# Second projection: a GpSimd copy turns each square, and left and right operands are made in turn

### What is the reference?

```python
# --- layer 0 ---
x = x + _L0_conv_ref(_gn(x), ...)          # projection, gating, einsum 'bikc,bjkc->bijc', layernorm
# --- layer 1 ---
def _L1_conv_ref(pair, Wa, ba, Wb, bb):
    left = jnp.einsum('bikd,ed->bike', pair, Wa) + ba
    right = jnp.einsum('bkjd,ed->bkje', pair, Wb) + bb
    upd = jnp.einsum('bikd,bkjd->bijd', left, right)
    return pair + upd
x = x + _L1_conv_ref(_gn(x), ...)
```

### What does the change do?

Only `project1` changes, apart from a block that frees earlier tensors so that the new ones fit in SBUF. A square is now split in 16 units of eight rows, held in a ring of four units. GpSimd copies each unit, high and low half, into `yth` and `ytl`, with columns outermost: it reads a row's values side by side and writes single fp16 values at a pitch of 256 bytes. The batches of `right` load rows of that copy, which are contiguous. Since a copy is whole only when its square is, a round now makes the `left` groups of square q in turn with the `right` groups of square q-1; there are ten rounds, the first with `left` alone and the last with `right` alone. ScalarE may split into a unit of the ring only when GpSimd has copied what was there.

```diff
+    UR = IB // 2
     with ExitStack() as ctx:
         sb = lambda n, s, d: ctx.enter_context(nc.sbuf_tensor("sq_" + n, s, d))
-        XR, SR = 4, 4
-        x = [sb(f"x{k}", [C, IB, 128], F32) for k in range(XR)]
-        yh = [sb(f"yh{k}", [C, 128, 128], F16) for k in range(2)]
-        yl = [sb(f"yl{k}", [C, 128, 128], F16) for k in range(2)]
+        XR, YR, SR = 4, 4, 4
+        x = [sb(f"x{k}", [C, UR, 128], F32) for k in range(XR)]
+        yh = [sb(f"yh{k}", [C, UR, 128], F16) for k in range(YR)]
+        yl = [sb(f"yl{k}", [C, UR, 128], F16) for k in range(YR)]
+        yth = [sb(f"yth{k}", [C, 128, 128], F16) for k in range(2)]
+        ytl = [sb(f"ytl{k}", [C, 128, 128], F16) for k in range(2)]
...
+        def rounds(engine, body):
+            body(0, 0, True, False)
             with engine.Fori(0, (SQUARES - 3) // 2) as i:
-                body(2 * i + 1, 1, True)
-                body(2 * i + 2, 0, True)
-            body(SQUARES - 2, (SQUARES - 2) % 2, True)
-            body(SQUARES - 1, (SQUARES - 1) % 2, False)
+                body(2 * i + 1, 1, True, True)
+                body(2 * i + 2, 0, True, True)
+            body(SQUARES - 2, (SQUARES - 2) % 2, True, True)
+            body(SQUARES - 1, (SQUARES - 1) % 2, True, True)
+            body(SQUARES, SQUARES % 2, False, True)
+        def steps(left, right):
+            return [(g, r) for g in range(G) for r in (False, True) if (right if r else left)]
...
             @block.tensor
             def _(pe):
-                def body(q, k, more):
-                    for g in range(2 * G):
-                        right = g >= G
-                        wh, wl = (p.lbh, p.lbl) if right else (p.lah, p.lal)
-                        if not right:
-                            pe.wait_ge(x_lo, q * (G * B) + B * (g + 1))
+                def body(q, k, left, right):
+                    for s, (g, r) in enumerate(steps(left, right)):
+                        wh, wl = (p.lbh, p.lbl) if r else (p.lah, p.lal)
+                        if r and g == 0:
+                            pe.wait_ge(turned, q * U)
                         for m in range(B):
-                            n = g * B + m
-                            pe.wait_ge(v_lo, q * BATCHES + (n + 1))
+                            n = s * B + m
+                            u = 2 * g + m // 2
+                            if not r and m % 2 == 0:
+                                pe.wait_ge(x_lo, q * U + (u + 1))
+                            pe.wait_ge(v_lo, first_batch(q) + (n + 1))
                             pe.matmul(bank[n % 8][:, :, :].rearrange("p i c -> p (i c)"), lhsT=p.half_ones[:, :],
-                                      rhs=p.kap1[:, 2 * int(right), :], start=True, stop=False)
-                            for u in range(QT):
-                                t = (g % G) * IB + m * QT + u
-                                hi = yh[k][:, :, t] if right else yh[k][:, t, :]
-                                lo = yl[k][:, :, t] if right else yl[k][:, t, :]
-                                dst = spread(n)[:, u, :] if right else bank[n % 8][:, u, :]
+                                      rhs=p.kap1[:, 2 * int(r), :], start=True, stop=False)
+                            for v in range(QT):
+                                if r:
+                                    t = g * IB + m * QT + v
+                                    hi, lo, dst = yth[1 - k][:, t, :], ytl[1 - k][:, t, :], spread(n)[:, v, :]
+                                else:
+                                    t = (m % 2) * QT + v
+                                    hi, lo, dst = yh[u % YR][:, t, :], yl[u % YR][:, t, :], bank[n % 8][:, v, :]
                                 pe.matmul(dst, lhsT=hi, rhs=wh[:, :], start=False, stop=False)
                                 pe.matmul(dst, lhsT=hi, rhs=wl[:, :], start=False, stop=False)
-                                last = pe.matmul(dst, lhsT=lo, rhs=wh[:, :], start=False, stop=(u == QT - 1))
+                                last = pe.matmul(dst, lhsT=lo, rhs=wh[:, :], start=False, stop=(v == QT - 1))
                             last.then_inc(projected, 1)
-                squares(pe, body)
+                rounds(pe, body)
+            @block.gpsimd
+            def _(pool):
+                def turn(q, k, u):
+                    at = slice(u * UR, (u + 1) * UR)
+                    pool.wait_ge(x_hi, q * U + (u + 1))
+                    pool.sem_inc(turning, 1)
+                    pool.tensor_copy(yth[k][:, :, at].rearrange("p j r -> p r j"), yh[u % YR][:, :, :])
+                    pool.wait_ge(x_lo, q * U + (u + 1))
+                    pool.sem_inc(turning, 1)
+                    pool.tensor_copy(ytl[k][:, :, at].rearrange("p j r -> p r j"), yl[u % YR][:, :, :]).then_inc(turned, 1)
+                def body(q, k, left, right):
+                    if left and right:
+                        pool.wait_ge(projected, first_batch(q))
+                    for u in range(U if left else 0):
+                        turn(q, k, u)
+                rounds(pool, body)
             @block.scalar
             def _(act):
                 for k in range(SR):
                     act.sem_inc(stored[k], 16)
-                def split(q, k, g, m):
-                    at = slice(m * QT, (m + 1) * QT)
-                    if m == 0:
-                        act.wait_ge(loaded[g % XR], (q * (G // XR) + (g // XR + 1)) * 16)
-                    act.activation(rows_of(yh[k], g, m), x[g % XR][:, at, :], ACT.Copy,
-                                   scale=p.st1[:, 0:1]).then_inc(x_hi, 1)
-                def body(q, k, more):
-                    for g in range(2 * G):
+                def split(q, u):
+                    act.wait_ge(loaded[u % XR], (q * (U // XR) + (u // XR + 1)) * 16)
+                    if not (isinstance(q, int) and q == 0 and u < YR):
+                        act.wait_ge(turned, q * U + u - (YR - 1))
+                    act.activation(yh[u % YR][:, :, :], x[u % XR][:, :, :], ACT.Copy, scale=p.st1[:, 0:1]).then_inc(x_hi, 1)
+                def split_next(q, g, j):
+                    u = 2 * (g + 1) + j
+                    split(q + u // U, u % U)
+                def body(q, k, left, right):
+                    for s, (g, r) in enumerate(steps(left, right)):
                         for m in range(B):
-                            n = g * B + m
+                            n = s * B + m
                             if m == 0:
-                                act.wait_ge(stored[g % SR], (q * (2 * G // SR) + (g // SR + 1)) * 16)
-                            act.wait_ge(projected, q * BATCHES + (n + 1))
-                            act.activation(half_of(g, 0, m), bank_of(g, n), ACT.Copy).then_inc(v_hi, 1)
-                            if more and m % 2:
-                                split(q + 1, 1 - k, g // 2, (g % 2) * 2 + m // 2)
-                for g in range(G):
-                    for m in range(B):
-                        split(0, 0, g, m)
-                squares(act, body)
+                                act.wait_ge(stored[s % SR], (first_group(q) // SR + (s // SR + 1)) * 16)
+                            act.wait_ge(projected, first_batch(q) + (n + 1))
+                            act.activation(half_of(s, r, 0, m), bank_of(n, r), ACT.Copy).then_inc(v_hi, 1)
+                            if left and m == 1 and not (isinstance(q, int) and q == SQUARES - 1 and g == G - 1):
+                                if right:
+                                    split_next(q, g, int(r))
+                                else:
+                                    split_next(q, g, 0)
+                                    split_next(q, g, 1)
+                split(0, 0)
+                split(0, 1)
+                rounds(act, body)
...
+                def split(q, u):
+                    dve.wait_ge(x_hi, q * U + (u + 1))
+                    dve.scalar_tensor_tensor(out=yl[u % YR][:, :, :], in0=x[u % XR][:, :, :], scalar=p.st1[:, 0:1],
+                                             in1=yh[u % YR][:, :, :], op0=ALU.mult, op1=ALU.subtract).then_inc(x_lo, 1)
...
```

More of the change, by code:

```diff
@@ L1209, in project1 @@
         x_lo = p.sem("sq_x_lo")
+        turning = p.sem("sq_turning")
+        turned = p.sem("sq_turned")
         projected = p.sem("sq_projected")
@@ L1214, in project1, with first_batch, first_group, half_of @@
         B = IB // QT
-        BATCHES = 2 * G * B
+        U = 2 * G
         SQUARES = KT * KT
         LO0 = 8
-        def squares(engine, body):
-            body(0, 0, True)
+        def rounds(engine, body):
+            body(0, 0, True, False)
             with engine.Fori(0, (SQUARES - 3) // 2) as i:
-                body(2 * i + 1, 1, True)
-                body(2 * i + 2, 0, True)
-            body(SQUARES - 2, (SQUARES - 2) % 2, True)
-            body(SQUARES - 1, (SQUARES - 1) % 2, False)
+                body(2 * i + 1, 1, True, True)
[5 more added lines that the diff above has]
```

(90 more changed lines are left out.)

### What does the profiler show before the change?

One profiled execution on the slowest core, in us unless ns is written; L12 is line 12 of the kernel. 1 busy time (PEld: TensorE's weight loads), 2 busy tenths in 40 slices (PEclk: granted clock), 3 DMA queues, 4 the chain that ended last, 5 costly groups with the idle time before them and its releaser, 6 DMA issues. The chain is left out here.

```text
span 4662.2 us, 77329 instructions
## 1 busy us (share of the span) xinstructions
PE 4042.8 (87%) x26789; PEld 2986.0 (64%) x26789; DVE 3058.9 (66%) x4141; ACT 2906.6 (62%) x3737; POOL 1898.5 (41%) x999
## 2 busy tenths in 40 slices
PE   5775999999997999996888888789888997787878
PEld 2443888888886888881222222288877786676766
DVE  6886677777775233337888888799999992222222
ACT  4663777777775555554666767598999883222222
POOL 4653666666664555554777777500000000000000
PEclk9897999999998999995777777799999998898989
DMA  5554688898887999985777777499888887999999
GB/s 202 197 194 180 231 299 296 293 311 307 300 290 241 376 395 394 394 314 210 264 264 267 268 263 277 181 309 269 266 245 245 254 254 280 408 409 408 409 408 351
DMA packets 1104957, 1366.03 MB, mean 293 GB/s; under 512 B 24603, under 2 KB 962901, under 8 KB 1098677
## 3 DMA queue, kind: packets, MB, share of 16 engines
q1 hardware_dynamic: 1104820, 1364.24, 82.5%
HBM read 833.59 MB, written 530.55 MB: 293 GB/s over the span
## 5 line engine op out<-in xcount | busy, mean ns | idle before, releaser
L795 PE MATMUL mix_bank<-mix_pb,mix_pa 128*128 128x384 f16 x2304 | 768.0, 333 | 208.3 <-DMA mix_pa<-a_parts 207.8
L796 PE MATMUL mix_bank<-mix_pb,mix_pa 128*128 128x384 f16 x2304 | 765.9, 332 | 0.0
L797 PE MATMUL mix_bank<-mix_pb,mix_pa 128*128 128x384 f16 x2304 | 765.1, 332 | 0.0
L1342 DVE TENSOR_TENSOR sq_stage<-sqbank,sq_stage 128x512 f16<-128x512 f32 x576 | 669.1, 2657 | 43.8 <-ACT sq_stage L1319 43.1
L626 PE MATMUL zset<-const_rows,pj_rt 128*128 128x256 f16 x2304 | 628.6, 273 | 44.7 <-POOL pj_yl L605 44.7
L1334 DVE SCALAR_TENSOR_TENSOR sq_yl<-sq_x,st,sq_yh 128x512 f16<-128x512 f32 x288 | 623.7, 3145 | 15.3 <-ACT sq_yh L1309 15.2
L629 PE MATMUL zset<-wl,pj_yh 128*128 128x256 f16 x2304 | 628.6, 273 | 0.0
L628 PE MATMUL zset<-wh,pj_yh 128*128 128x256 f16 x2304 | 628.6, 273 | 0.0
L630 PE MATMUL zset<-wh,pj_yl 128*128 128x256 f16 x2304 | 628.5, 273 | 0.0
L1319 ACT ACTIVATE sq_stage<-sqbank 128x512 f16<-128x512 f32 x576 | 543.2, 1165 | 92.1 <-PE sqbank L1296 53.1
L680 DVE SCALAR_TENSOR_TENSOR zset<-zset,pj_sig 128x512 f32<-128x512 f32 x576 | 401.9, 699 | 267.6 <-ACT pj_sig L652 267.6
(11 more groups left out here) (223 smaller groups left out, 10177.1 us busy)
## 6 DMA issues: line engine op xcount, KB each, us to landing
mix_pb<-b_parts SPq DMA_DIRECT2D x128, 1152.0 KB, 11.2
mix_pa<-a_parts SPq DMA_DIRECT2D x128, 1152.0 KB, 12.8
x_rows<-in_x SPq DMA_DIRECT2D x24, 3072.0 KB, 13.9
r_rows<-r_full SPq DMA_DIRECT2D x24, 3072.0 KB, 18.5
a_parts<-pj_stage_a SPq DMA_DIRECT2D x72, 1024.0 KB, 5.0
b_parts<-pj_stage_b SPq DMA_DIRECT2D x72, 1024.0 KB, 8.0
ab_sum<-mix_o SPq DMA_DIRECT2D x128, 576.0 KB, 9.5
join_x<-in_x SPq DMA_DIRECT2D x96, 768.0 KB
```

What stands on the lines that cost most here:

```text
L795: pe.matmul(dst, lhsT=a_hi, rhs=b_hi, start=(kt == 0), stop=False)
L796: pe.matmul(dst, lhsT=a_hi, rhs=b_lo, start=False, stop=False)
L797: last = pe.matmul(dst, lhsT=a_lo, rhs=b_hi, start=False, stop=(kt == KT - 1))
L1342: dve.tensor_tensor(half_of(g, 1, m), bank_of(g, n), half_of(g, 0, m), ALU.subtract).then_inc(v_lo, 1)
```

### What were the times without the change?

| | before |
|---|---|
| time, median of 3 runs | 4654.02 us (4642.85 to 4663.73) |
| time of the profiled execution | 4663.98 us |
| span of the profiled execution | 4662.2 us |
| mean granted TensorE clock | 0.911 |
| busy: TensorE, VectorE, ScalarE, GpSimd | 87%, 66%, 62%, 41% of the span |

### What happened to the run time?

Run time went up by 12.4%.

The changed kernel takes 5233.05 us (median of 4 runs, 5224.58 to 5235.02) against 4653.74 us before: 1.1242 times as long, 95% interval 1.1214 to 1.127. The profiled execution spans 5233.2 us, 571 us more than before. Nearly all of that, 565 us, lies in the second projection: from its first to its last matmul it took 870 us before (3027 to 3897) and takes 1435 us now (3022 to 4458).

The account below looks back on a forecast made before the run. GpSimd's copy was taken to set the round: 64 us plus some 11 of mutual hold-up, 75; nine rounds and a last 28 us make 703, 178 less than 881, hence 4475 us, 8 times in 10 between 4330 and 4700.

Parts of the forecast that it names:

- the cost of a copy: Second projection, GpSimd's added copy of each unit: 0.94 to 2.37 us from other instructions' paces, taken as 2.0, 64 us a round.
- the strongest way to a slower kernel: GpSimd's single-value writes at a 256-byte pitch: 3.5 us a copy, 112 us a round, 4809 us; slower at all 0.24.
- what the other engines need: Second projection, all 64 batches at the left pace: TensorE 57 us a round, VectorE 55 us.
- the forecast's saving of 178 us: Second projection: nine rounds and a last right half take 703 us instead of 881.
- the slow half of a square: Right half, 2.17 us a batch against 0.89 left: column loads cost TensorE directly and lengthen VectorE's split and eviction.
- the ring lets the copy set the round: Ring of four units ties splits to GpSimd's copy, so GpSimd sets the round when slower than 57 us.
- the 11 allowed: Some 11 us a round in which split and copy hold each other up, raising 64 us to 75.

### Why was the prediction wrong?

**The main cause.** GpSimd writes single fp16 values at a 256-byte pitch at 4.6 ns a value: a copy of 1024 values took 4736 ns while no other engine worked, and adds 4.82 us in the changed kernel, where GpSimd hardly pauses (16.4 us ahead of all 288 copies). With 32 copies a round is 32 x 4.82 = 154 us, against 97 us for a square before (870 / 9). Nine such rounds and a last one of right batches alone (32 x 1.5 = 48 us) make 1436 us; the projection took 1435 us, against 870 before, which is 565 of the 571 us that the profiled execution lost. With the same copies kept as rows the kernel took 4561 us, with the pitch moved to the reading side (runs of eight values written side by side) 4578 us, and with one copy of the two left out 4605 us.

**The step that failed: the cost of a copy.** The forecast bounded GpSimd's copy of 1024 values by 0.94 us (a memset's pace) and 2.37 us (a two-input addition's) and took 2.0 us. Both rows are of GpSimd instructions that write side by side, so neither bounds a write at a pitch; the real cost, 4.82 us, is twice the upper bound. The forecast named the danger itself, as the strongest way to a slower kernel, but priced it at 3.5 us a copy and 4809 us, and gave it less than one chance in four.

**A second step that failed: what the other engines need.** The forecast let all 64 batches of a round go at the pace of left ones, 57 us of TensorE. With the rows copied as rows, at 1.1 to 1.6 us a copy, the round is 83 us. Two terms were missing:

- A right batch does not reach the left pace by contiguous weights. Right matmuls also write their PSUM bank at a pitch of four values. The time of a right batch where no splits run beside it, at a granted clock of 1.00, on the left in the kernel before, on the right in the changed kernel with the copy keeping rows as rows:

| | columns loaded as weights | contiguous weights |
|---|---|---|
| bank written at a pitch | 1.66 us | 1.49 us |
| bank written side by side | 1.59 us | 0.87 us |

  The Trainium skill, "SBUF — State Buffer", section "Door 1: The DMA port swizzle", notes that any non-contiguous access pattern in PSUM slows matmuls down significantly; the runs agree, 1.49 against 0.87 us a batch.

- The queue of transfers was not priced. A round loads 8.4 MB and stores 16.8 MB; at the 307 GB/s that it reached with the DMA engines always busy (share 1.06) that is 82 us. With right batches at 0.87 us TensorE would need 56 us, and the round still took 82. This is argued from the shares, as no run changed the bytes, and 82 us need not be the least: in the kernel before the queue moved 333 GB/s for 48 us, at which a round's bytes would take 76 us (an estimate).

```profile
3132.00:3180.00 48.00, 46.73 (x519) 41.18 (x515) 48.00 (x61) 43.98 (x60) 0.00 (x0) 1.00 1.12 333
```

So no run with a quick copy came near the forecast's saving of 178 us: the best, with rows copied as rows and the bank written side by side, took 4545.68 us, 92 less than the kernel before on the same chip.

**What held, and what held in part.** The forecast put the slow half of a square down to column loads, which slow TensorE directly and VectorE's split and eviction beside them (6310 and 5560 ns, queueing included). For the split this holds: in the first round of the kernel before, where the records hardly overlap, it takes 737 ns until the column loads begin (first row, 3060 to 3072 us) and 2023 ns beside them (second row, 3076 to 3090 us). With contiguous loads and the copy keeping rows as rows a split of 1024 values, twice the size, takes 1452 ns.

```profile
L1334 DVE SCALAR_TENSOR_TENSOR sq_yl<-sq_x,st,sq_yh 128x512 f16<-128x512 f32 x7 | 5.2, 737 | 0.0
L1334 DVE SCALAR_TENSOR_TENSOR sq_yl<-sq_x,st,sq_yh 128x512 f16<-128x512 f32 x5 | 10.1, 2023 | 0.8 <-ACT sq_yh L1309 0.7
```

For the eviction it does not: in the last square before, with no splits, VectorE's takes 688 ns beside column loads, against 691 ns beside contiguous ones (last round with rows copied as rows). Most of the 5560 ns was queueing; whether the slow split or ScalarE, slower too beside column loads, set that queue was not taken apart. And directly in TensorE, as the table shows, the bank written at a pitch costs nearly as much as the columns.

That the ring lets the copy set the round held: ScalarE's split waits 235.5 of 400 us for it. And the split and the copy do hold each other up, but for the round it is 2.7 us (32 x 4.82 less 32 x 4.736), not the 11 allowed: it is the split that waits. One of 1024 values takes 1285 ns alone and 3681 ns in the changed kernel (3500 to 3900 us), where it ends shortly after the copy beside it:

```profile
3505.36 3.81 DVE L1378 SCALAR_TENSOR_TENSOR sq_yl<-sq_x,st,sq_yh 128x1024 f16<-128x1024 f32 x1 [3.43 <-ACT sq_yh L1348]
```

That split ends at 3509.17; GpSimd's copy began at 3503.72 and ended at 3508.71. In a block of their own, ahead of the projection, six such copies let six splits of a running sequence through in 30 us, where 23 would fit alone. The Trainium skill, "SBUF — State Buffer", section "SBUF: two separate sides", describes a port pair that GpSimd and a VectorE instruction with two SBUF inputs share as an exclusive lock for the whole instruction. The trace agrees in that one split gets through to a copy; it does not in that the whole instruction is locked, and the measurement decides: a copy and a split in turn would take 4736 + 1285 = 6021 ns, while with both running a copy took 4983.

### What carries over to other kernels?

An engine's pace is known only for the pattern that a row shows: before a forecast rests on an access at a pitch, time six of them alone, reading and writing apart. When a transposing copy has to put the pitch on one side, put it on the reading side on GpSimd: 1898 ns (read at the pitch, written side by side) against 4736 ns (the reverse) for the same 1024 values. In the kernel, where only runs of eight values are written side by side, such a copy took 2.2 to 2.7 us on average. And before counting what a stage gains, work out the bytes that it moves in a round over the rate reached where its DMA share is full: here 82 us, which left some 15 of the 97 us that a square took, where the forecast had counted 57 us of TensorE and no transfers.

### What was not expected of the hardware?

- The side of the pitch: 1042 ns for rows as rows, 1898 ns when 256-byte pitches are read, 4736 ns when they are written (1024 fp16 values on each of 128 partitions, GpSimd alone). The Trainium skill, "GPSIMD Engine Reference", section "7. Performance pitfalls for Q7 kernels", puts reads with a step of more than 8 bytes at half as much again for each value. Here it is 1.82 times, and the measurement decides.
- TensorE's column loads slow ScalarE's eviction while it runs. In the right half of the last square before (3850 to 3890 us), and in the last round with rows copied as rows (3740 to 3780 us), ScalarE's groups are:

```profile
L1319 ACT ACTIVATE sq_stage<-sqbank 128x512 f16<-128x512 f32 x25 | 28.7, 1169 | 15.1 <-PE sqbank L1296 14.8
```

```profile
L1361 ACT ACTIVATE sq_stage<-sqbank 128x512 f16<-128x512 f32 x27 | 16.1, 597 | 25.0 <-PE sqbank L1315 25.0
```

ScalarE is often idle in both, so this is no queueing: the same eviction takes 1169 ns beside column loads and 597 ns beside contiguous ones. In the kernel before with its bank written side by side, column loads kept, it was 1137 ns. The section "SBUF: two separate sides" of the Trainium skill's "SBUF — State Buffer" says that TensorE, ScalarE and VectorE's own pair of ports never wait on anyone. These rows do not bear that out for ScalarE beside column loads, and they decide; the cause was not isolated further.
